# Softmax of the convolution weights moved to ScalarE in token order, with four product buffers

## The diff under test

The softmax is taken before the turn, in token order. For each tile ScalarE issues 16 exponentials, one for each head, of 128x32 elements with a stride of 16 elements; each has the negated maximum as bias and gives the sum of its row. To have the bias by one reduction, the energies are kept negated, the reduction is a minimum, and the exponential has the scale -1. ScalarE's instruction after the turn becomes a copy. GpSimd's subtraction and TensorE's sums are gone. The products have four buffers for two; the two new ones share an arena with the expert rows. The order of the work changes on every engine: `divide` and `means` come ahead of the first product, the inverse ahead of the second, and ScalarE's `gap_exp` comes behind the last `softmax` of an iteration.

```diff
+        rows_io = sb("rows_io", [P, 2 * CT * (SLOT_W + C)])
...
+        _, io_two = carve(rows_io)
+        _, prod_more = carve(rows_io)
...
         w12_sb = two("w12_sb", [P, 2 * F])
         w3_sb = two("w3_sb", [P, FT, C])
-        xb = two("xb", [P, CT, SLOT_W])
+        xb = io_two("xb", [P, CT, SLOT_W])
         send_at = two("send_at", [P, CT], u32)
-        yb = two("yb", [P, CT, C])
+        yb = io_two("yb", [P, CT, C])
...
         gated = conv_two("gated", [P, KP, H])
         energy = conv_two("energy", [P, KP, H])
-        e_max = two("e_max", [P, H])
-        e_sub = conv_two("e_sub", [P, KP, H])
+        e_min = two("e_min", [P, H])
+        e = conv_two("e", [P, KP, H])
+        e_sum = two("e_sum", [P, GT, H])
         eT = conv_two("eT", [P, 4, GN])
-        prod = prod_two("prod", [P, 4, GN])
+        prod = prod_two("prod", [P, 4, GN]) + prod_more("prod", [P, 4, GN])
         w_inv = conv_sb("w_inv", [P, GT, H])
         inv_wide = conv_sb("inv_wide", [P, GT, D, H])
...
                 eng.wait_ge(s["gated_ready"], tile(i, q, j))
-                eng.wait_ge(s["sub_ready"], tile(i, q, j) - 2)
+                eng.wait_ge(s["soft_ready"], tile(i, q, j) - 2)
                 eng.tensor_tensor(energy[j % 2][:, :, :], gated[j % 2][:, :, :], stt_sb[:, :, :],
                                   ALU.add).then_inc(s["energy_ready"], 1)
-            def sub(i, q, j):
-                eng.wait_ge(s["max_ready"], tile(i, q, j))
-                eng.wait_ge(s["eT_ready"], tile(i, q, j) - 2)
-                eng.tensor_tensor(e_sub[j % 2][:, :, :], energy[j % 2][:, :, :],
-                                  over(e_max[j % 2][:, :], 1, KP), ALU.subtract).then_inc(s["sub_ready"], 1)
             scale_shift("z", 0)
...
             for g in range(-1, NG + 2):
                 old, late, next_ = g - 2 in ALL, g - 1 in ALL, g + 1 in ALL
-                if g + 1 in ALL:
-                    shift_x(*row(g + 1))
                 if old:
-                    scatter(*row(g - 2), 1, range(0, 3 if g == NG else 4 if late else 8))
+                    scatter(*row(g - 2), 1, range(0, 3 if late else 8))
                 if late:
                     scale_shift("v", g - 1)
-                if g == NG:
-                    scatter(*row(g - 2), 1, range(3, 6))
                 if next_:
                     add(*row(g + 1), 0)
+                if old and late:
+                    scatter(*row(g - 2), 1, range(3, 4))
                 if late:
                     scale_shift("r", g - 1, 1)
                     number_rows(*row(g - 1), 1)
-                if g == NG:
-                    scatter(*row(g - 2), 1, range(6, 8))
-                if next_:
-                    add(*row(g + 1), 1)
-                    sub(*row(g + 1), 0)
-                if old and late and g < NG:
-                    scatter(*row(g - 2), 1, range(4, 6))
-                if next_:
-                    add(*row(g + 1), 2)
-                    sub(*row(g + 1), 1)
-                if old and late and g < NG:
-                    scatter(*row(g - 2), 1, range(6, 7))
-                if next_:
-                    add(*row(g + 1), 3)
-                    sub(*row(g + 1), 2)
-                if old and late and g < NG:
-                    scatter(*row(g - 2), 1, range(7, 8))
-                if next_:
-                    sub(*row(g + 1), 3)
+                for j in range(1, GT):
+                    if next_:
+                        add(*row(g + 1), j)
+                if old and late:
+                    scatter(*row(g - 2), 1, range(4, 5))
                 if g + 2 in ALL:
                     scale_shift("z", g + 2)
+                if old and late:
+                    scatter(*row(g - 2), 1, range(5, 7))
+                if next_:
+                    shift_x(*row(g + 1))
+                if old and late:
+                    scatter(*row(g - 2), 1, range(7, 8))
             settle(B - 1, 1)
...
                                ACT.Tanh, scale=0.5).then_inc(s["tanh_ready"], 1)
-            def exp(i, q, j):
+            def softmax(i, q, j):
+                eng.wait_ge(s["min_ready"], tile(i, q, j))
+                eng.wait_ge(s["eT_ready"], tile(i, q, j) - 2)
+                if j == 0:
+                    eng.wait_ge(s["inv_ready"], grp(i, q) - 2)
+                for h in range(H):
+                    ins = eng.activation(e[j % 2][:, :, h], energy[j % 2][:, :, h], ACT.Exp,
+                                         bias=e_min[j % 2][:, h:h + 1], scale=-1.0,
+                                         accum_out=e_sum[q % 2][:, j, h:h + 1])
+                ins.then_inc(s["soft_ready"], 1)
+            def copy_e(i, q, j):
                 eng.wait_ge(s["eT_ready"], tile(i, q, j))
                 if j == 0:
                     eng.wait_ge(s["prod_ready"], eighth(i, q, 7) - 16)
-                    eng.wait_ge(s["norm_ready"], grp(i, q) - 2)
                 eng.activation(eT[q % 2][:, :, P * j:P * (j + 1)], bank[4][:, :].rearrange("p (g n) -> p g n", g=4),
-                               ACT.Exp).then_inc(s["exp_ready"], 1)
+                               ACT.Copy).then_inc(s["exp_ready"], 1)
             def widen_inverse(i, q):
...
@@ -834,28 +830,40 @@
                 late, now, next_ = g - 1 in ALL, g in ALL, g + 1 in ALL
                 if next_:
                     tanh(*row(g + 1), 0)
+                if now:
+                    widen_inverse(*row(g))
                 if late:
                     v_rows(*row(g - 1))
                 if next_:
-                    for j in range(1, GT):
-                        tanh(*row(g + 1), j)
+                    tanh(*row(g + 1), 1)
+                if now:
+                    copy_inverse(*row(g))
+                if next_:
+                    tanh(*row(g + 1), 2)
                 if late:
                     route_rows(*row(g - 1))
                 if next_:
-                    exp(*row(g + 1), 0)
+                    softmax(*row(g + 1), 0)
+                    tanh(*row(g + 1), 3)
                 if late:
                     turned(*row(g - 1), 1)
+                if next_:
+                    softmax(*row(g + 1), 1)
+                if late:
                     copy_twin(*row(g - 1), 1)
                 if next_:
-                    for j in range(1, GT):
-                        exp(*row(g + 1), j)
-                if now:
-                    widen_inverse(*row(g))
-                    copy_inverse(*row(g))
+                    copy_e(*row(g + 1), 0)
+                    softmax(*row(g + 1), 2)
+                    copy_e(*row(g + 1), 1)
                 if g + 2 in ALL:
                     z_rows(*row(g + 2))
+                if next_:
+                    softmax(*row(g + 1), 3)
+                    copy_e(*row(g + 1), 2)
                 if late:
                     gap_exp(*row(g - 1), 1)
+                if next_:
+                    copy_e(*row(g + 1), 3)
...
                                             over(same_head[:, :], 1, K), ALU.mult))
                 if step == 6:
-                    chain(eng.tensor_scalar(dyn_w[:, :, :], dyn_w[:, :, :], 0.5, None, ALU.mult))
-                    chain(eng.tensor_scalar(bpe_sb[:, 0, :, :], bpe_sb[:, 0, :, :], 0.5, None, ALU.mult))
+                    chain(eng.tensor_scalar(dyn_w[:, :, :], dyn_w[:, :, :], -0.5, None, ALU.mult))
+                    chain(eng.tensor_scalar(bpe_sb[:, 0, :, :], bpe_sb[:, 0, :, :], -0.5, None, ALU.mult))
+                    chain(eng.tensor_scalar(stt_sb[:, :, :], stt_sb[:, :, :], -1.0, None, ALU.mult))
                 if step > 6:
                     at = 32 * (step - 7)
...
@@ -1181,9 +1190,9 @@
             def biggest(i, q, j):
                 eng.wait_ge(s["energy_ready"], tile(i, q, j))
-                eng.wait_ge(s["sub_ready"], tile(i, q, j) - 2)
-                eng.tensor_reduce(e_max[j % 2][:, :], energy[j % 2][:, 0:K, :].rearrange("p k h -> p h k"),
-                                  AX.X, ALU.max).then_inc(s["max_ready"], 1)
+                eng.wait_ge(s["soft_ready"], tile(i, q, j) - 2)
+                eng.tensor_reduce(e_min[j % 2][:, :], energy[j % 2][:, 0:K, :].rearrange("p k h -> p h k"),
+                                  AX.X, ALU.min).then_inc(s["min_ready"], 1)
             def product(i, q, o):
                 p, g, odd = q % 2, o // 2, o % 2
@@ -1191,14 +1200,13 @@
                     eng.wait_ge(taps_loaded[p], half(i, q, 0, 8))
                     eng.wait_ge(s["exp_ready"], tile(i, q, GT - 1))
-                eng.wait_ge(s["prod_added"], eighth(i, q, o) - 2)
-                eng.tensor_tensor(prod[odd][:, :, :], taps[p][:, odd:D:2, 8 * g:8 * g + GN],
+                eng.wait_ge(s["prod_added"], eighth(i, q, o) - 4)
+                eng.tensor_tensor(prod[o % 4][:, :, :], taps[p][:, odd:D:2, 8 * g:8 * g + GN],
                                   over(eT[p][:, g, :], 1, 4), ALU.mult).then_inc(s["prod_ready"], 1)
             def invert(i, q):
```

(92 more changed lines are left out.)

## What the kernel has to compute

```python
ci = cumsum(x, axis=1) / counts                  # running mean of the normalized x
pc = ci @ W_pe + b_pe                            # 8 -> 62, per head
dyn, gate = pc[..., :31], pc[..., 31:]
energy = stt + sigmoid(gate) * dyn               # 31 taps
w = softmax(energy, axis=-1)
out = sum_k w[:, :, k] * padded_ci[:, t + k]     # 31 taps
v = layernorm(out @ W_fc.T + residual)           # then added to x
```

## Baseline

| what | value |
|---|---|
| time, median of 3 runs | 1037.64 us (1037.33 to 1038.61) |
| the profiled execution: its own time, its span | 1038.34 us, 1036.5 us |
| busy over the span: PE, DVE, ACT, POOL | 781.8, 642.9, 304.0, 694.9 us |
| the eight `divide` of the convolution (L1208), first and last start | 469.8 and 779.5 us |
| busy in the stretch from 575 to 610 us: PE, DVE, ACT, POOL | 24.01, 28.66, 8.46, 28.69 us |
| VectorE products (L1195), 64 of them | 150.0 us, 2347 ns each |
| GpSimd subtractions (L631), from 440 to 760 us, 28 of them | 40.7 us |
| VectorE waits from 559 to 745 us: for GpSimd's sum (L624 to L1185); all that are listed | 22.7 us; 33.9 us |

### Its profile

One profiled execution on the slowest core, in us unless ns is written; L12 is line 12 of the kernel. 1 busy time (PEld: TensorE's weight loads), 2 busy tenths in 40 slices (PEclk: granted clock), 3 DMA queues, 4 the chain that ended last, 5 costly groups with the idle time before them and its releaser, 6 DMA issues. The chain is left out here.

```text
span 1036.5 us, 15702 instructions
## 1 busy us (share of the span) xinstructions
PE 781.8 (75%) x5264; PEld 617.3 (60%) x5264; DVE 642.9 (62%) x1543; ACT 304.0 (29%) x592; POOL 694.9 (67%) x539
## 2 busy tenths in 40 slices
PE   4666661699999993498677776768673399999993
PEld 3556551699999991244343424334231399999993
DVE  5777777367545541588969787878783145455541
ACT  2222110344444431222221223222121234443440
POOL 5246677268787773475787868787664567787774
PEclk9977555699999996789787878888675599999997
DMA  9992121244444435663461708163502235544434
GB/s 203 225 226 82 52 64 47 62 81 83 85 84 84 83 32 117 92 76 54 58 101 30 116 18 109 41 86 61 69 28 93 71 50 93 99 87 81 82 32 102
DMA packets 102258, 86.55 MB, mean 84 GB/s; under 512 B 8305, under 2 KB 85745, under 8 KB 102129
## 3 DMA queue, kind: packets, MB, share of 16 engines
q1 hardware_dynamic: 75056, 66.70, 32.4%
q0 software_dynamic: 27136, 19.02, 13.6%
HBM read 48.41 MB, written 39.39 MB: 85 GB/s over the span
## 5 line engine op out<-in xcount | busy, mean ns | idle before, releaser
L555 POOL DMA_INDIRECT resid<-yb,send_at x160 | 251.1, 1569 | 94.1 <-DVE yb L1077 51.6
L1392 PE MATMUL bank<-xbT_hi,w_lo 128*128 128x256 f32 x640 | 196.0, 306 | 5.3 <-DVE xbT_lo L1058 5.2
L1394 PE MATMUL bank<-xbT_hi,w_hi 128*128 128x256 f32 x640 | 182.5, 285 | 0.0
L1393 PE MATMUL bank<-xbT_lo,w_hi 128*128 128x256 f32 x640 | 182.4, 285 | 0.0
L1067 DVE TENSOR_TENSOR hid<-silu_g,bank 128x512 f32<-128x512 f32 x160 | 109.9, 687 | 94.0 <-PE bank L1394 68.4
L1195 DVE TENSOR_TENSOR arena_w<-taps,arena 128x2048 f32<-128x2048 f32 x64 | 150.0, 2347 | 11.4 <-DMA taps<-ci_pad 6.6
L1417 PE MATMUL bank<-w_sb,hid 128*128 128x128 f32 x1280 | 155.6, 275 | 0.0
L1417 PEld LDWEIGHTS bank<-w_sb,hid 128*128 128x128 f32 x1280 | 149.9, 192 | 0.0
L738 ACT ACTIVATE silu_g<-bank 128x512 f32<-128x512 f32 x160 | 94.2, 589 | 178.0 <-PE bank L1394 177.7
L517 POOL DMA_INDIRECT slots<-xf,scatter_at x64 | 102.4, 1600 | 59.4 <-DVE scatter_at L1050 39.3
L1392 PEld LDWEIGHTS bank<-xbT_hi,w_lo 128*128 128x128 f32 x640 | 123.7, 193 | 7.4 <-DVE xbT_lo L1058 6.4
(11 more groups left out here) (171 smaller groups left out, 1265.6 us busy)
## 6 DMA issues: line engine op xcount, KB each, us to landing
taps<-ci_pad SPq DMA_DIRECT2D x56, 268.0 KB, 9.7
slots<-arena_w SPq DMA_DIRECT2D x16, 650.0 KB, 12.9
xb<-slots SPq DMA_DIRECT2D x16, 650.0 KB, 6.8
w_sb<-w12T SPq DMA_DIRECT2D x16, 512.0 KB, 3.9
w_sb<-w3T SPq DMA_DIRECT2D x16, 256.0 KB, 4.3
resid<-X SPq DMA_DIRECT2D x16, 256.0 KB, 2.3
resid<-yb,send_at POOLq DMA_INDIRECT x160, 3.3
taps<-ci_pad SPq DMA_DIRECT2D x8, 267.5 KB, 15.7
```

Of the source, the lines that this page charges most:

```text
L555: eng.indirect_dma_start(resid[r], bass.IndirectOffsetOnAxis(send_at[b][:, t:t + 1], 0), yb[b][:, t, :], None, compute_op=ALU.add).then_in ...
L1392: eng.matmul(to, ws[1], xs[0], start=True, stop=False)
L1393: eng.matmul(to, ws[0], xs[1], start=False, stop=False)
L1394: return eng.matmul(to, ws[0], xs[0], start=False, stop=True)
```

## Measured

The edit cost 3.0% of the run time.

The kernel takes 1068.32 us after the change (median, 1067.44 to 1068.78) against 1037.49 us before in the same measurement: a ratio of 1.0297, 95% interval 1.0284 to 1.0310. It is slower by 3%. The profiled execution took 1067.96 us with a span of 1066.2 us.

A forecast was written before the change was run, and what follows sets the result against it. VectorE set the iteration before; after, a loop through ScalarE's exponentials and place was to set it. About +34 us for eight iterations, +8 for the first group and -4 at the end: 1037.6 + 38, predicted 1075 us, 80% range 1035 to 1125.

The forecast's parts named there:

- The price of an exponential: On ScalarE, a 128x32 exponential with bias and row sum takes 0.30 us in sequence, 4.8 us a tile, 19 an iteration.
- The loop: In the convolution, from divide through the exponentials and place: 48.4 us an iteration against 44.2, about +34 over eight iterations.
- What it was compared with: A convolution iteration before the change: 44.2 us, from (779.5 - 469.8) / 7, set by VectorE.
- The first group: At the start, the first group's softmax has nothing to hide behind: about +8 us.
- The end: The last iterations lose a few waits: about -4 us.
- `place` closes the loop: place, 2.8 us, waits for the gap exponential behind the last softmax; the next divide, means and gates stand behind place.

## Afterwards

### Why the prediction was right in direction and size, and where its terms missed

The change makes the kernel slower because the softmax of a tile went from one short exponential to 16, each with a sum to be read, and because two fixed orders make the next iteration wait for the end of that series: on ScalarE the gap exponential, which the end of the routing (`place`) waits for, comes behind it, and on TensorE the last sum of products, which `divide` waits for, comes behind the turn of the last tile. Of the 29.7 us by which the span grew, 22.0 are lost up to the second `divide`, where the series have little to hide behind, and 5 in the four full iterations. Without the sums the kernel took 1024.7 us, with one exponential a tile (no minimum, no sums) 990.4 us, against 1068.3 us as changed and 1037.5 us before. With the same 64 exponentials an iteration, but the gap exponential on ScalarE and the last sum of products on TensorE moved ahead of the last series, it took 1041.0 us. Its full iterations then took 45.2 us, less than the 47.6 of the kernel before; what was left of the loss is the start, where the first `divide` still came 9.4 us later.

- **The price of an exponential** was set at 0.30 us in sequence, from bounds of 0.2 and 0.34 plus an unknown for the sums. It measured 0.332 us: 0.239 for the exponential, within the bounds, and 0.093 for reading the sum. So 21.3 us an iteration, not 19.2. The Trainium skill, "ScalarE: Activation LUTs", section "What ACT_TABLE_LOAD costs", gives 280 ns + 0.833 ns per element for an activation with one pointer operand, and 93 ns of overlap back to back; an estimate from it is 307 ns for 32 elements alone and 214 in sequence. The trace has 340 and 239 for elements that lie 16 apart, so the measurement stands 33 and 25 ns above the estimate.
- **The loop**, from `divide` over the first minimum over the taps, four series, the gap exponential and `place` back to `divide`, was put at 48.4 us. The full iterations measure (729.95 - 534.15) / 4 = 48.95 us. Its terms hold too, read from one of them: 18.2 us to the end of the first minimum (19.2 forecast), 1.5 for the routing rows, 26.0 for the series and the work between them (24.9), 2.5 for `place` (2.8), and 0.7 for TensorE's last sum, which had not been forecast.
- **What it was compared with failed.** The prediction took 44.2 us for an iteration of the kernel before, the mean of seven intervals. That mean holds a first interval of 42.3 us and a last of 30.0, in which part of the work is missing. The four full iterations took (702.56 - 512.10) / 4 = 47.6 us. So the loss in the steady state was 1.3 us an iteration, 5 us in all, and with the other intervals 13.7 us, where +34 had been forecast.
- **The first group** was put at +8 us and measured +15.4. Before, its exponentials were done at 426.6 us and VectorE's first product waited for the taps until 431.7. After, its four series run from about 420 to 444 us with little beside them (from 420 to 445 us ScalarE is busy for 24.7 us, each other engine for 5 to 6), and the first product starts at 446.6, 15.0 us later. The interval behind the first `divide`, still without routing, grew by another 6.6 us, from 42.3 to 48.9. The fill of the pipeline so cost 22.0 us, four times what the four full iterations lost together.
- **The end** was put at -4 us; the last two intervals and the rest measured +0.2, +1.6 and +0.6. The forecast gain did not come.
- **`place` closes the loop** was half of the mechanism. Moving the gap exponential alone changed nothing (1067.8 us), because TensorE's `count` and last sum stand behind the turn of the last tile. Moving those two alone gave 15.5 us, some 5 of them in the first iteration, which has no `place`; both moves gave 27.3. The Trainium skill, "PSUM — Partial Sum Buffer", section "Engine vs sequencer instructions", says of TensorE that "MATMULs start and complete in program order". The trace agrees, with a first `divide` that waits 9.9 us for a sum whose last product was done at 475.4 us, and which started at 483.2, behind the turn that had waited for ScalarE until 482.2.

By the spans of the two profiles the loss is 15.4 us up to the first `divide`, 13.7 in the seven intervals and 0.6 behind the last, 29.7 us, against 38 forecast. The total came nearer than its parts, because their errors had opposite signs: the seven intervals were priced 20 us too high, the first group and the end together 12 too low. That the size came out is in this part luck.

What stays open: TensorE's granted clock from 490 to 730 us was 0.81 before and 0.73 after the change. In the iteration that ends at 583.1 us TensorE had idled for 3.3 us before the last turn, waiting for ScalarE, and the turn then took 1.09 us and the last sum 1.94, where other turns and sums of the same form in this kernel take 0.66 and 1.07. On the loop that is 0.4 us for the turn and at most 0.7 for the sum, the time that `divide` waits for it: 1.1 us an iteration, an estimate from these rows; it was not tried by itself. With one exponential a tile the clock in that stretch was 0.86, so a part of what that run gained may be the clock's. Nor was it tried what the four product buffers, the new order and the work taken from GpSimd and TensorE are each worth.

### What to carry to other kernels

Splitting one wide activation into many narrow ones trades idle time of an engine for latency: here ScalarE had the room (busy for 161 of 240 us after the change), but the series of 5.3 us a tile came to lie in front of work of other engines that did not need it. When a stage grows longer, look on every engine for work that stands behind it in the fixed order, for the same wait can be held twice, and taking away one of the two can show nothing, as ScalarE's did here (1067.8 us against 1068.3). Compare a forecast loop with full iterations, not with the mean over filling and draining, and price the fill by itself.

### What the runs showed of the hardware that was not expected

An activation with a sum over its row comes as two instructions, with an accumulator reading of 195 ns, which adds 0.093 us to each in sequence: 16 activations of 128x32 take 5.3 us with the sums and 3.9 us without, and one activation of 128x512 takes 0.62 us.
